# A state-space kernel: states carried one step further, column sums as products, evictions of the input stage split over two engines

## What was changed

`PV` is filled one power further: its last column now starts as A b, computed at the start of each half by `first_mix`, one product and `first_column`, and the taps and output products read columns 1 to 128 of `PV` and `WP`. So the last column of `WP` is not needed and its one-column products (`w128`) go. The first tap, c.b, is computed once in `first_tap` and added to `DmT`. The row sums on VectorE go; the sums come from one-column products of `Uring` with a constant of -0.5, and `input_sums` scales them. ScalarE evicts the even channels' input states in `even_inputs`; VectorE adds the odd ones.

```diff
+            def even_inputs(half, q):                      # ScalarE
+                act.wait_ge(S["parca_r"], 2)
+                act.wait_ge(S["sb_r"], 8 * half + q + 1)
+                act.wait_ge(S["u_mm"], 8 * half + q + 1)
+                ps = PS[:, q % 4, :].rearrange("p (g c a) -> p g a c", g=4, a=2)
+                for i in range(4):
+                    g = half * HG + 4 * q + i
+                    ins = act.activation(PV[:, 4 * q + i, H0:H0 + NC], ps[:, i, 0, :], ACT.Identity, scale=parca[:, 0, g:g + 1],
+                                         bias=SB[:, g:g + 1])
+                ins.then_inc(S["ua_r"], 1)
...
                 if half:
-                    act.wait_ge(S["scan_h"], half * SSTEPS)
-                act.activation(PV[:, :, PW - 1], BCT[:, half * HG:(half + 1) * HG], ACT.Copy).then_inc(S["v0_r"], 1)
+                    act.wait_ge(S["o_mm"], 2 * half * HG)
...
-                act.wait_ge(S["w128_mm"], half + 1)
-                act.activation(WP[:, :, 0], PS[:, 5, 0:HG], ACT.Copy).then_inc(S["w128_ev"], 1)
...
                     act.activation(Uring[:, q % 2, :], PS[:, 6 + q % 2, :], ACT.Copy).then_inc(S["ut_ev"], 1)
+                    if q:
+                        even_inputs(half, q - 1)
...
+            def first_mix(half):                           # VectorE
+                chain(dve.tensor_copy(ones16.rearrange("p (c n) -> p c n", n=NS), mask8[:, :].unsqueeze(2).to_broadcast([P, GC, NS])))
+                chain(dve.reduce_sum(colm, ident[:, :].rearrange("p (c n) -> p n c", n=NS), AX.X))
+                dve.tensor_tensor(mix, BCT[:, half * HG:(half + 1) * HG].unsqueeze(2).to_broadcast([P, HG, NS]),
+                                  colm.unsqueeze(1).to_broadcast([P, HG, NS]), ALU.mult).then_inc(S["mix_r"], 1)
+            def first_column(half):
+                dve.wait_ge(S["ld_A"], 16 * (half + 1))
+                dve.wait_ge(S["mix_mm"], half + 1)
+                chain(dve.tensor_tensor(prod, PV[:, :, PW:PW + NS], PS[:, 6, :].rearrange("p (g m) -> p g m", m=NS), ALU.mult))
+                dve.reduce_sum(PV[:, :, PW - 1], prod, AX.X).then_inc(S["v0_r"], 1)
+            def first_tap():
+                dve.wait_ge(S["ld_k0"], 32)
+                dve.wait_ge(S["ld_small"], 48)
+                chain(dve.tensor_tensor(Bk, Bk, Ck, ALU.mult))
+                chain(dve.reduce_sum(casa[:, 0:QB], Bk, AX.X))
+                chain(dve.tensor_tensor(DmT[:, :], DmT[:, :], casa[:, 0:QB], ALU.add))
+            def input_sums(half, q):
+                dve.wait_ge(S["sum_mm"], 8 * half + q + 1)
+                g = half * HG + 4 * q
+                dve.scalar_tensor_tensor(out=SB[:, g:g + 4], in0=PS[:, 5, 4 * q:4 * q + 4], scalar=-2.0, in1=CST[:, NG + g:NG + g + 4],
+                                         op0=ALU.mult, op1=ALU.mult).then_inc(S["sb_r"], 1)
...
-                dve.wait_ge(S["lvl_ev"], base + STEPS)
-                sums = SB[:, half * HG:(half + 1) * HG]
-                for o in range(OCT):
-                    ins = dve.reduce_sum(sums[:, 8 * o:8 * o + 8], PV[:, 8 * o:8 * o + 8, 0:L], AX.X)
-                chain(ins)
-                dve.tensor_tensor(sums, sums, CST[:, NG + half * HG:NG + (half + 1) * HG], ALU.mult).then_inc(S["sv_r"], 1)
...
-                dve.wait_ge(S["sv_r"], half + 1)
+                input_sums(half, 0)
                 for q in range(8):
                     n = 8 * half + q
-                    dve.wait_ge(S["u_mm"], n + 1)
+                    if q < 7:
+                        input_sums(half, q + 1)
+                    dve.wait_ge(S["ua_r"], n + 1)
-                    for i in range(4):
-                        ins = dve.tensor_scalar(PV[:, 4 * q + i, H0:H0 + NC], ps[:, i, 0, :], parca[:, 0, g:g + 1], SB[:, g:g + 1],
-                                                ALU.mult, ALU.add)
-                    chain(ins)
...
+                    if half == 0 and g == HG - 12:
+                        first_mix(1)
+                    if half == 0 and g == HG - 8:
+                        first_column(1)
...
+            pe.wait_ge(S["mix_r"], 1)                      # TensorE, ahead of the levels
+            pe.matmul(PS[:, 6, :], ones16, mix, start=True, stop=True).then_inc(S["mix_mm"], 1)
...
-                            mm = pe.matmul(PS[32 * e:32 * e + 32, 4, b * P:(b + 1) * P], CM[:, g, :], PV[:, g, 0:L],
+                            mm = pe.matmul(PS[32 * e:32 * e + 32, 4, b * P:(b + 1) * P], CM[:, g, :], PV[:, g, 1:L + 1],
                                            start=(m == 0), stop=(m == 3))
-                pe.wait_ge(S["bdt_r"], base + STEPS + OCT)
-                for g in range(HG):
-                    for e in QD:
-                        mm = pe.matmul(PS[e:e + BW, 5, g:g + 1], BDs[e:e + BW, (base + STEPS + g // 8) % BDR, g % 8, :],
-                                       WP[e:e + BW, g, L:L + 1], start=True, stop=True)
-                mm.then_inc(S["w128_mm"], 1)
...
                     pe.wait_ge(S["ut_ev"], n + 1)
+                    if n:
+                        pe.wait_ge(S["sb_r"], n)
+                    for i in range(4):
+                        mm = pe.matmul(PS[:, 5, 4 * q + i:4 * q + i + 1], Uring[:, q % 2, i * P:(i + 1) * P], half_neg[:, 0:1], start=True, stop=True)
+                    mm.then_inc(S["sum_mm"], 1)
...
+                pe.wait_ge(S["sb_r"], 8 * (half + 1))
                 pe.matmul(PS[:, 5, HD:2 * HD], suffix, kts, start=True, stop=True).then_inc(S["yb_mm"], 1)
...
-                                pe.matmul(PS[:, gi % 4, ci], WP[ri, gi, 0:L], BDH[ri, gi % 4, :, :], start=(i == 0), stop=False,
+                                pe.matmul(PS[:, gi % 4, ci], WP[ri, gi, 1:L + 1], BDH[ri, gi % 4, :, :], start=(i == 0), stop=False,
```

More of the change, by code:

```diff
@@ L131, in adaln_ssm_kernel @@
         CM = UR.rearrange("p (g c) -> p g c", c=4 * GC)
+        ones16, colm = C0[:, 3072:3200], C0[:, 3200:3216]
+        prod, mix = (C0[:, c:c + HG * NS].rearrange("p (g m) -> p g m", m=NS) for c in (3072, 3584))
+        Bk, Ck = (SA[:, 64 * i:64 * (i + 1)].rearrange("p (k n) -> p k n", n=NS) for i in range(2))
         Uring = C0[:, 5120:6144].rearrange("p (r w) -> p r w", r=2)
@@ L203, in adaln_ssm_kernel @@
                      "bn_r", "rst_r", "xh_r", "dchain", "pchain", "em_r", "pick_r", "cst_mm", "cst_ev", "parca_r", "suf_r",
-                     "ksa_r", "ktt_mm", "ktt_ev", "yb_mm", "yb_ev", "sv_r",
-                     "bdp_r", "bdt_r", "lvl_mm", "lvl_ev", "scan_h", "cm_r", "kz_r", "tz_r", "k_mm", "w128_mm", "w128_ev", "kt_r", "k_saved",
+                     "ksa_r", "ktt_mm", "ktt_ev", "yb_mm", "yb_ev", "sum_mm", "sb_r", "ua_r",
+                     "bdp_r", "bdt_r", "lvl_mm", "lvl_ev", "scan_h", "cm_r", "kz_r", "tz_r", "k_mm", "ld_k0", "mix_r", "mix_mm", "kt_r", "k_saved",
                      "ut_mm", "ut_ev", "u_mm", "u_ev", "bdh_r", "o_mm", "t_mm", "y_ev", "bz_r",
@@ L254, in _ @@
                 load_x(c)
+                if c == XR - 1:
+                    with nc.allow_non_contiguous_dma(reason="columns of a few hundred elements"):
+                        for dst, src in ((Bk, Bm_in), (Ck, Cm_in)):
+                            sp.dma_start(dst, src.rearrange("(k p) n -> p k n", p=P)).then_inc(S["ld_k0"], 16)
                 if c >= XR - 1 and (c - XR + 1) % MOD_GAP == 0 and (c - XR + 1) // MOD_GAP < 6:
@@ L562, in _ @@
                         act.activation(kts, PS[:, 4, HD:2 * HD], ACT.Copy).then_inc(S["ktt_ev"], 1)
+                even_inputs(half, 7)
                 act.wait_ge(S["yb_mm"], half + 1)
-                act.wait_ge(S["sv_r"], half + 1)
                 act.activation(PV[:, :, 0:GC], PS[:, 5, HD:2 * HD].rearrange("p (g h) -> p g h", h=GC), ACT.Copy).then_inc(S["yb_ev"], 1)
@@ L760, in last_weights @@
                     dve.wait_ge(S["prep_r"], 2)
+            dve.wait_ge(S["bct_ev"], 1)
+            first_mix(0)
+            def input_sums(half, q):
[3 more added lines that the diff above has]
+                                         op0=ALU.mult, op1=ALU.mult).then_inc(S["sb_r"], 1)
             for half in range(HALVES):
@@ L766, in _ @@
                         power_mats(half, n)
+                    if half == 0 and n == 0:
+                        first_column(0)
+                    if half == 0 and n == 6:
+                        first_tap()
                     if half == 0:
@@ L801, in _ @@
                 chain(dve.tensor_copy(ktu, PS[:, 4, 0:HD].rearrange("p (b w) -> p b w", b=2)))
-                chain(dve.tensor_tensor(ktu[:, :, L - 1], ktu[:, :, L - 1], DmT[:, 2 * half:2 * half + 2], ALU.add))
+                chain(dve.tensor_copy(ktu[:, :, L - 1], DmT[:, 2 * half:2 * half + 2]))
                 for b in range(2):
@@ L809, in _ @@
                 dve.wait_ge(S["parca_r"], 2)
-                dve.wait_ge(S["sv_r"], half + 1)
+                input_sums(half, 0)
                 for q in range(8):
                     n = 8 * half + q
```

(13 more changed lines are left out.)

## The computation

```python
h = layernorm(x) * (1 + ca) + sa                    # [1, 8192, 512]
def step(h, x_t):                                   # A [512,16,16], Bm, Cm [512,16], Dm [512]
    h = einsum('dnm,bdm->bdn', A, h) + Bm[None] * x_t[..., None]
    y_t = einsum('dn,bdn->bd', Cm, h) + Dm * x_t
    return (h, y_t)
_, y = scan(step, zeros, swapaxes(h, 0, 1))
# then x + ga * (x_in + gelu(layernorm(y)) @ W_out.T + b_out), and the FFN
```

## Baseline

| what | value |
|---|---|
| median of 3 runs | 837.72 us |
| profiled execution, own time | 836.48 us |
| its span in the trace | 834.5 us |
| granted TensorE clock, mean | 0.943 |
| busy: PE / PEld / DVE / ACT / POOL | 744.0 / 509.5 / 550.8 / 422.0 / 470.8 us |
| first product of the levels (L1000) starts at | 8.77 us |
| L1020, one-column products, x256 in both halves | 9.9 us on PE |
| ScalarE's copy to `Uring` (L559), x16, mean | 598 ns |
| ScalarE's 128x32 copy (L551) | 0.23 us |
| DMA share, 0 to 20 and 20 to 45 us | 0.80, 0.80 |
| DMA share, 80 to 115 and 115 to 145 us | 0.35, 0.04 |

### One profiled run, no edit

The page is one execution under the profiler, slowest core; times in us unless marked ns, Lnnn a source line. Parts: engine busy times, 40 slices in busy tenths (PEclk is TensorE's granted clock), DMA queues, the critical chain, the costliest instruction groups (busy, mean ns, idle before and its releaser), DMA issues. The chain is left out here.

```text
span 834.5 us, 25100 instructions
## 1 busy us (share of the span) xinstructions
PE 744.0 (89%) x10283; PEld 509.5 (61%) x10283; DVE 550.8 (66%) x1249; ACT 422.0 (51%) x897; POOL 470.8 (56%) x657
## 2 busy tenths in 40 slices
PE   5677978898999998887897999999999999999974
PEld 5654866876789987864673455555555555455541
DVE  7755948753453368832554468888888888887766
ACT  1644952110012332100103588888888888888863
POOL 5544640752435522732418898777777778877500
PEclk9878989999999989998897999999999999999986
DMA  8865500229930000249854200222322222231113
GB/s 241 285 238 190 180 2 15 57 68 203 221 81 4 4 16 3 59 115 216 190 130 176 101 1 28 100 80 98 102 102 102 79 99 84 95 102 51 50 52 126
DMA packets 110849, 86.51 MB, mean 104 GB/s; under 512 B 48784, under 2 KB 82192, under 8 KB 110736
## 3 DMA queue, kind: packets, MB, share of 16 engines
q1 hardware_dynamic: 110736, 84.92, 34.5%
HBM read 67.60 MB, written 17.30 MB: 102 GB/s over the span
## 5 line engine op out<-in xcount | busy, mean ns | idle before, releaser
L1137 PE MATMUL PS<-arenaC,arenaA 128*128 128x512 f32 x512 | 242.5, 606 | 0.0
L380 POOL TENSOR_TENSOR arenaC<-arenaA,par 128x512 f32<-128x512 f32 x104 | 107.4, 1041 | 102.0 <-ACT arenaA L570 64.2
L1137 PEld LDWEIGHTS PS<-arenaC,arenaA 128*128 128x128 f32 x512 | 90.4, 191 | 88.0 <-issue 83.5
L626 ACT ACTIVATE arenaA<-PS,ffc 128x256 f32<-128x256 f32 x256 | 128.5, 577 | 17.1 <-PE PS L1184 15.0
L1000 PE MATMUL PS<-arenaA,arenaC 64*64 64x80 f32 x1792 | 121.5, 237 | 14.5 <-DVE arenaC L713 14.2
L901 DVE SCALAR_TENSOR_TENSOR PS<-arenaA,ffc,PS 128x256 f32<-128x256 f32 x224 | 108.9, 486 | 27.4 <-ACT arenaA L626 9.2
L1003 PE MATMUL PS<-arenaA,arenaC 64*64 64x64 f32 x1792 | 118.9, 222 | 0.0
L713 DVE STREAM_TRANSPOSE arenaC<-arenaC 128x512 f32<-128x512 f32 x104 | 73.3, 706 | 62.4 <-POOL arenaC L380 57.0
L1000 PEld LDWEIGHTS PS<-arenaA,arenaC 64*64 64x64 f32 x1792 | 93.1, 139 | 20.8 <-DVE arenaC L713 12.3
L725 DVE TENSOR_TENSOR XY<-PS,arenaA 128x256 f32<-128x256 f32 x128 | 48.4, 420 | 81.5 <-PE PS L1111 81.3
L1003 PEld LDWEIGHTS PS<-arenaA,arenaC 64*64 64x64 f32 x1792 | 97.8, 138 | 0.3 <-issue 0.3
(11 more groups left out here) (174 smaller groups left out, 1192.1 us busy)
## 6 DMA issues: line engine op xcount, KB each, us to landing
arenaC<-kernel_taps SPq DMA_DIRECT2D x64, 256.0 KB, 4.0
arenaC<-in_L_attn_x SPq DMA_DIRECT2D x32, 256.0 KB, 4.5
XY<-in_L_attn_x SPq DMA_DIRECT2D x32, 256.0 KB, 6.0
arenaC<-kernel_taps SPq DMA_DIRECT2D x64, 128.0 KB, 4.2
arenaC<-in_L_attn_x SPq DMA_DIRECT2D x15, 512.0 KB, 3.6
out<-arenaC SPq DMA_DIRECT2D x15, 512.0 KB, 2.7
XY<-in_L_wmod SPq DMA_DIRECT2D x6, 1024.0 KB, 8.0
XY<-in_L_attn_x SPq DMA_DIRECT2D x11, 512.0 KB, 3.6
```

Of the source, the lines that this page charges most:

```text
L380: gp.tensor_tensor(BDs[:, step % BDR, :, :].rearrange("p g (a m) -> p g a m", m=NS), src, msk, ALU.mult).then_inc(S["bdp_r"], 1)
L626: act.activation(rr[:, h % RELU_RING, :], PS[:, bank, 0:FP * P], ACT.Relu, scale=W1c[:, h:h + 1], bias=b1c[:, h:h + 1]).then_inc(S["relu_r ...
L1137: mm = pe.matmul(PS[:, 2 + t, :], zT[:, u % 2, q, t * P:(t + 1) * P], WoT[:, q, :], start=False, stop=(q == QB - 1))
```

## Expected

TensorE's order between the last level of powers and the chunk scan was taken as critical, with TensorE becoming the input stage's pacer. 2 x 7.1 us less about 1.5 gave 12.7 us: 825.0 us, between 820.0 and 831.5 us.

## Timing with the edit

The edit saved 0.6% of the run time.

The changed kernel takes 834.29 us (median of 11 runs; the kernel before, beside it, 838.22 us). The ratio is 0.994 with a 95% interval of 0.9916 to 0.9965, so it is faster by 5.0 us (2.9 to 7.0): faster, as forecast, but by less than half of the forecast 12.7 us, and outside the range of 820.0 to 831.5 us. The ratio leaves out runs over 1.5% above the fastest of the same kernel, here the one of 839.27 us.

The account below looks back on a forecast made before the run.

Parts of the forecast that it names:

- the column sums on TensorE: Input stage, each round: four one-column products, 0.42 us of weight loads; TensorE's round from 1.6 to about 2.05 us, stage 18.5 to 20.5 us.
- The removed block, first half: Between tap products and state transposes: deleting TensorE's 1.8 us wait and the one-column products saves 7.1 us.
- The removed block, second half: Same place in the other half: said to have the same products, so deletion saves 7.1 us there too.
- ScalarE's part: Input stage rounds: 0.60 us for the copy and about 1.0 us for four small evictions, staying under TensorE's round.
- What was set against the gain: Levels start about 1.4 us later, mostly absorbed, and one 0.6 us product in the output loop; about 1.5 us off.
- The clock behind the block: First products behind the one-column block ran at a low clock; a higher clock would give back a microsecond or so.

## Afterwards

### Why the prediction was wrong

The direction was right, and most of what the removal of the one-column products was to win did come; the price of what replaced them was wrong. The prediction said 12.7 us faster, and 5.0 us were measured.

**The main cause: the column sums on TensorE cost twice what was forecast, and TensorE paces the rounds.** The change moves the sums of the states to one-column products, four in each of the sixteen rounds of the input stage. The prediction priced them at 0.42 us per round, by the weight loads of the four transposes beside them, and so had the stage, from the first transpose to the second scan step, stay at 18.5 to 20.5 us. This is the step that failed. The trace shows two weight loads for each such f32 product and one for each transpose: 0.97 us of loads per round, a round of 2.39 us instead of the forecast 2.05 us, and a stage of 22.4 to 23.9 us against 19.2 to 19.9 us before. With one sum product per round in place of four (and its result used for all four), the loads fell to 0.30 us, the round to 1.72 us, and the kernel to 823.84 us, 10.3 us under the changed kernel. With the sums back on VectorE as row sums the kernel took 828.49 us, 5.7 us under it. So the stage gave back 6.6 us (3.9 and 2.7 us, means of two traces each) of the 12.4 us that the removal had won.

The kernel before could have told this. The prediction speaks of 128 one-column products in the removed block; the code makes 64 in each half (32 channel groups, two products each), and 128 is the number of records in the row, two for each product.

**The removed block, first half.** Forecast 7.1 us; the way from the tap products' start to the first transpose became 7.9 us shorter (10.6 to 2.7 us). The surplus is tap products at a higher clock in one of two traces.

**The removed block, second half.** The prediction said "7.1 us per half" after reading only the first half. In the second half no wait for VectorE's transposes stood ahead of the block, and the clock was full for most of its products: it cost 4.4 us before, and the removal won 4.5 us. That is 2.6 us too much in the sum. An estimate from these two errors comes close to what was measured: 0.34 us too little in each of sixteen rounds is 5.4 us, and with the 2.6 us the forecast 12.7 us becomes 4.7 us.

**ScalarE's part.** It was forecast to stay under TensorE's round, and that held, though its four evictions take 1.29 us and not the estimated 1.0 us. With VectorE evicting all channels again the round is the same 2.39 us and the time 833.17 us beside 834.14 us. What the prediction did not name is the end of the stage: TensorE waits there 0.60 us for the last states instead of 1.28 us, which makes the stage 0.7 us shorter per half. In the kernel before that wait was 2.57 us, and in three of the four scans traced the clock was low for some microseconds behind it. In the changed kernel's scans the clock stays full, and they are 1.1 and 0.6 us shorter; which part of the change brings this was not tried apart.

**What was set against the gain.** The prediction took off about 1.5 us: a start of the levels 1.4 us later, called mostly absorbed, and one product of 0.6 us, which add up to 1.5 us only if more than half of the delay stays. The levels start 1.8 us later (10.55 us instead of 8.77 us), and no delay of the tap products can be seen: in six traces with the late start they begin at 112.3 to 116.0 us, in the two of the kernel before at 113.7 and 115.2 us. The product in the output loop takes 1.12 us, two records on 512 columns, and the loop is 1.8 to 2.5 us longer than the 60.0 us of both traces of the kernel before. In these two traces a stretch of low clock (mean 0.97 over the loop) goes with it, as in the traces with one sum product per round (62.8 us) and with the block put back (63.8 us, mean 0.95). With row sums on VectorE the loop had no such stretch and took 60.9 us, but with all evictions on VectorE it took 63.5 us without one, with 5.5 us of waits for the taps' transfers in place of 2.8 to 3.7 us. So the product explains 1.1 us; what makes up the rest, and what lowers the clock there, was not tried and stays open.

**The clock behind the block.** The prediction expected a microsecond or so from it, and an estimate from the traces agrees. In the kernel before, VectorE's first eviction of each half waits for TensorE while the clock is low. First half, then second:

```profile
129.59 1.10 DVE L817 TENSOR_SCALAR arenaA<-PS,b1f 128x64 f32<-128x64 f32 x4 [2.79 <-PE PS L1046]
```

```profile
308.48 1.10 DVE L817 TENSOR_SCALAR arenaA<-PS,b1f 128x64 f32<-128x64 f32 x4 [2.29 <-PE PS L1046]
```

From the first transpose to the end of the first round's products it is 3.7 to 3.8 us there. The same work at the full clock, with the row sums on VectorE and no block, takes 2.4 us. So the lower clock cost about 1.3 to 1.4 us per half; any gain of it is already in the stage's net 3.9 and 2.7 us. That the block brings the low clock about was tried: put back into the changed kernel, it was followed in the second half by 10.2 us at a granted clock of 0.50, and it cost 16 to 20 us in all (849.95 us as the median of the lower three of its four runs, 853.77 us of all four).

The Trainium skill, "TensorE: Matmul & The Clock Gate", section "What's actually happening", says that the clock is gated by how busy the array has recently been. The busy time of a profile's records is no measure of that here: by its records TensorE was busy throughout the block of the second half (4.44 us of 4.44 us), and the clock fell to 0.50 all the same. The Trainium skill, "TensorE: Matmul & The Clock Gate", section "LDWEIGHTS (loading the stationary operand)", sets a load by its columns; by its formula 128 columns are an estimated 107 ns. The traces come near it, with 0.42 us for four loads and 0.97 us for eight, 105 and 121 ns each. So the number of loads, more than their length, was the mistake.

### What to carry to other kernels

Price a new product by a row of the same kind, and set the records of the row against the calls in the code: a transpose was one load and one product in these traces, every other f32 product that was counted here (taps, block, column sums, the added product) two of each, and with one column the loads are nearly all that counts. Read a repeated block in each of its places, since its waits and its clock can differ (7.1 and 4.4 us here). Before work is moved to an engine that waits in a stage, add it to that engine's round: TensorE took over as the pacer at 2.39 us, where VectorE had needed 1.95 us.

### What the runs showed of the hardware

A dense block of 64 one-column f32 products (128 records) on quarter arrays, in which TensorE was busy by its records throughout (4.44 us), went with a fall of the granted clock to half, 1.2 of 2.4 GHz. In the second half of the kernel before, the clock was low for 6.7 us, from the block's last 1.2 us on; the second trace shows the same, with 0.50 from 302.10 or a little before to about 308.4 and the block's end at 303.46. With the block put back into the changed kernel it was low for 10.2 us behind it. The changed kernel's rounds, of 128-column and one-column products in turn, ran at the full clock from the first on, in both halves of both its traces. ScalarE's small evictions and its copies overlapped: 1.29 us for four and 0.61 us for a copy fitted into rounds of 1.72 us.
